# Channel gate and normed projections as one stage, a folded gate matrix, and the attention's end in another order

## The chip, the cores and the metric

The kernel runs on all 8 cores of one Trainium2 chip as one program. The metric is device time in microseconds (us) of the slowest core; the profiler records one execution. The engines of a core work side by side, each through its own instructions in order, and wait for one another by semaphores: TensorE (PE; PEld are its weight loads), VectorE (DVE), ScalarE (ACT), GpSimd (POOL), and SyncE (SP), which issues DMAs. POOL issues DMAs too.

## The reference

Input are four images of 192 channels and 56 x 56 pixels. Four layers follow each other; the change touches the end of the first, the second, and the beginning of the third.

```python
# layer 0: 7x7 window attention (6 heads), then a two-layer mixer
out = einsum('bnckhw,bnkhw->bnchw', patches, softmax(attn)).reshape(Bx, C, Hx, Wx)
out = _conv1x1(out, proj_w, proj_b)
x1 = shortcut + out
h = _conv1x1(x1, c1_w, c1_b)              # 192 -> 768 channels
h = gelu(h)
h = _conv1x1(h, c2_w, c2_b)               # 768 -> 192
x = x1 + h
# layer 1: channel gate
g = einsum('nchw,oc->nohw', x, wg1)       # 192 -> 32
g = relu(batch_norm(g)).mean(axis=(2, 3))
xg0 = (relu(tanh(g @ wg2.T + bg2)) + beta)[0]        # of image 0 alone
p_mid = round(xg0[:31] / xg0.sum() * c)   # borders between channel groups
filt = ...                                # 7x7 basis of the group of each channel
xp = x.reshape(n, c, 7, 8, 7, 8).mean(axis=(3, 5))
y = relu(batch_norm(sum(xp * filt) @ w1d[:, :, 1].T + b1d))
x = x * y[:, :, None, None] + x
# layer 2 begins: y = conv1x1(layernorm over channels of x, qkv_w, qkv_b)
```

## The kernel before

Each core holds two images, image 0, whose gate statistic every image needs, and its own (image 1 below). The 192 channels of both lie in three tiles of 128 partitions: tile 0 is image 0's channels 0 to 127, tile 1 has image 0's last 64 in its lower half and image 1's first 64 in its upper half, tile 2 is image 1's other 128. The program is a list of stages; each ends with its semaphores cleared and a barrier of all engines (L116, L117).

*window_attention* runs 12 heads (six of each image). SLOTS = 52 steps make a head's time, and each step names what an engine does for the head that is being convolved, for the one before (hb) and for the one before that (hs). So heads 10 and 11 end in steps with no convolution beside them. For a head, turn_back (L715) turns its weights into the bank pbt, ScalarE's back (L820) copies them; 16 selects (L735) spread them into bands, which band_of clips on VectorE (L1118) or ScalarE (L842); eight weighs (L752) multiply the bands by the values, in two halves; finish (L851) copies the result. There is one band buffer, which the second half's bands may take when the first half is weighed.

*mixer* runs 7 strips of 448 pixels of each image: project (output projection), expand (192 to 768 channels, 12 gelus on ScalarE, L1494), mix (768 to 192), and gate, which multiplies image 0's result by wg1 (L1458, L1459). Products of high precision are three products of rounded parts (L94, fp32r: high by high, low by high, high by low); others are plain fp32, two records each. Image 0's result of mix is used by the gate alone. On PE the strip's order is expand(s), project(s+1), gate(s−1), mix(s).

*channel_gate* is a chain of some 45 small instructions, each linked to the one before by a semaphore; TensorE does its small products (L1648 to L1668).

*window_inputs* scales x by the gate, norms it over channels and projects it in strips: bias products (L1895 to L1898) for the folded norm bias, then mean(0) (L101) with the averaging matrix gm, which holds the gate (L2006). POOL clears buffers (L1846 to L1849) and stores the borders of the outputs from their zeros.

Of the kernel before, what the change touches and what calls it, by code (L numbers as in the profile page):

```python
# [10 lines left out]
F32 = mybir.dt.float32  # L11
# [383 lines left out]
def window_attention(nc, qkvp, dm_wT, dm_b, rel_bias, sel, onehot, ident, att):  # L395

    with ExitStack() as ctx:
# [86 lines left out]
        back_evac = sem("b_back_evac")  # L484
        v_turned = sem("b_v_turned")
# [12 lines left out]
        LAST = SLOTS * (NH + 2)  # L498
# [136 lines left out]
        def _(pe):  # L635
# [68 lines left out]
            def turn_back(h, q):  # L704
# [5 lines left out]
                if 7 * h + q:  # L710
                    pe.wait_ge(back_evac, 7 * h + q)
                for dp in range(2):
                    for n in range(4):
                        o = 448 * dp + 112 * n
                        mm = pe.transpose(pbt[:, o:o + 112], px[:, 4 * q + n, 2 * dp:2 * dp + 2, :].rearrange("p d k -> p (d k)"), idb[0:112, 0:112])  # L715
                mm.then_inc(back_turned, 1)

            def select(h, x):
                hf, dp, c0 = groups(x)
                n = 16 * h + x  # L720
                if x == 0:
                    pe.wait_ge(back_evac, 7 * h + 4)
                if x == 8:
                    pe.wait_ge(back_evac, 7 * h + 7)
# [14 lines left out]
            def weigh(h, x):  # L739
# [9 lines left out]
                for d in range(4):  # L749
                    for g in range(ng):  # L750
# [3 lines left out]
                                       band[:, d, :, t, :, aa, :].rearrange("p c r i -> p r c i"), start=(d == 0), stop=(d == 3))  # L754
                mm.then_inc(weighted, 1)

            for slot in range(LAST):
# [13 lines left out]
                if hb is not None and hb % 4 == 0 and r in VT_AT:  # L771
                    turn_v(hb // 4, VT_AT.index(r))

        @block.scalar
        def _(a):
# [39 lines left out]
            def back(h, q):  # L815
                if q == 0 and h:
                    a.wait_ge(selected, 32 * h)
                a.wait_ge(back_turned, 7 * h + q + 1)
                for dp in range(2):
                    last = a.activation(at[:, dp, :, 8 * q:8 * q + 8, :],  # L820
                                        pbt[:, 448 * dp:448 * dp + 448].rearrange("p (n c i) -> p c n i", c=CL, i=NI), ACT.Copy)
# [12 lines left out]
            def band_of(h, x):  # L834
# [3 lines left out]
                if h or x >= 8:  # L838
                    a.wait_ge(weighted, 8 * h + 4 * (x // 8))
                for sl in range(2):  # L840
                    a.wait_ge(selected, 2 * (16 * h + x) + sl + 1)
                    a.activation(band[:, 2 * dp + sl, c0:c0 + 2, :, :, :, :].rearrange("p c t r a i -> p (c t r a i)"),  # L842
# [17 lines left out]
            for slot in range(LAST):  # L860
# [17 lines left out]
                if hb is not None and r == 15:  # L878
                    a.wait_ge(centred, 4 * hb + 4)
                    ptaps = taps_of(0, NT)  # L880
                    a.activation(ptaps, ptaps, ACT.Exp).then_inc(exp_done, 1)
                if hb is not None and r in (21, 29):
                    a.wait_ge(prob_ready if r == 21 else rest_ready, hb + 1)
                    if r == 21 and hb:
                        a.wait_ge(back_turned, 7 * hb)
                    o = 0 if r == 21 else 14
                    a.activation(px[:, :, :, o:o + 14].rearrange("p (t r) d k -> p t (r d) k", r=2),
                                 groups_of, ACT.Copy).then_inc(hi_ready if r == 21 else mid_ready, 1)
# [4 lines left out]
                if hb is not None and hb % 4 == 0 and r in VT_AT:  # L893
                    values(hb // 4, VT_AT.index(r))

        @block.vector
        def _(v):
# [212 lines left out]
            def band_of(h, x):  # L1110
# [3 lines left out]
                if h or x >= 8:  # L1114
                    v.wait_ge(weighted, 8 * h + 4 * (x // 8))
                for sl in range(2):
                    v.wait_ge(selected, 2 * (16 * h + x) + sl + 1)
                    v.tensor_scalar(band[:, 2 * dp + sl, c0:c0 + 2, :, :, :, :].rearrange("p c t r a i -> p (c t r a i)"),  # L1118
                                    selection(h, x)[0:124, sl, 0:392], 0.0, None, ALU.max).then_inc(band_vector, 1)

            for slot in range(LAST):
# [34 lines left out]
                if hb is not None and r == 31:  # L1156
                    low(hb)

# [68 lines left out]
def mixer(nc, x, att, proj_wT, c1_wT, c2_wT, vec, x1, xp, kept, later):  # L1227
# [3 lines left out]
    with ExitStack() as ctx:  # L1231
# [9 lines left out]
        gw = sb("c_gw", [128, 2, NF])  # L1241
# [6 lines left out]
        hid_hi, hid_lo = sb("c_hidh", [128, 6, 2, CH]), sb("c_hidl", [128, 6, 2, CH])  # L1248
        w1 = hid[:, :, :, :].rearrange("p a b n -> p (a b n)")[:, 0:3 * F].rearrange("p (t o) -> p t o", t=3)
        out = [sb(f"c_out{i}", [128, 3, 8, PW]) for i in range(2)]  # L1250
        act = sb("c_act", [NF, CH])
        pool_sum = sb("c_pool", [128, 3, 7, 7])
# [9 lines left out]
        gate_loaded = sem("c_gate_loaded")  # L1262
        kept_loaded = sem("c_kept_loaded")
        wide_set = sem("c_wide_set")
        in_loaded = [sem(f"c_in_loaded{i}") for i in range(2)]
# [20 lines left out]
        gate_product = sem("c_gate_product")  # L1286
# [2905 lines left out]
```

## Time and profile before

| what | us |
|---|---|
| three runs | 2357.4, 2240.98, 2287.35; median 2287.35 |
| profiled execution | 2249.27 |
| its span on the slowest core (core 2) | 2247.5 |
| spans of the eight cores | 2215.7 to 2247.5 |
| mean granted TensorE clock of the cores | 0.878 to 0.900 of full speed |

The engines' busy time over the span is 1792.3 us for PE (80%), 1530.0 for VectorE (68%), 976.6 for ScalarE (43%) and 555.7 for POOL (25%). These are means over stages with different limits, so the stretches of the edited places are read apart. Of the span the attention ends near 872, the mixer runs from 872 to 1114, the gate from 1114 to 1129, and the normed projections begin there. A granted clock of 0.50 is 1.2 GHz, 1.00 is 2.4 GHz.

### The profile page before, as it was taken

How to read it: one execution, taken by the hardware profiler on the slowest of the kernel's cores; microseconds unless marked ns; L12 is line 12 of the kernel's file. 1: busy time of each engine (PE TensorE's matmuls, PEld its weight loads, DVE VectorE, ACT ScalarE, POOL GpSimd, SP SyncE). 2: the span in 40 equal slices, each digit the busy share in tenths (PEclk: the TensorE clock that was granted, in tenths of full speed). 3: DMA queues.
4: the chain of work that ended last, by engine and by line, in shares of the span. 5: the costliest groups of instructions: out<-in, count | busy, mean ns of one | idle time of the engine just before them, and what ended most of it. 6: DMA issues, size and time to landing. Idle time of an engine off the chain costs nothing. (4 is left out here: it accounts for less than half of the span.)

```text
span 2247.5 us, 33968 instructions; the slowest of 8 cores (2215.7 to 2247.5 us)
## 1 busy us (share of the span) xinstructions
PE 1792.3 (80%) x13703; PEld 1114.0 (50%) x13703; DVE 1530.0 (68%) x1939; ACT 976.6 (43%) x1622; POOL 555.7 (25%) x405
## 2 busy tenths in 40 slices
PE   1934799999999985999778587578878895788885
PEld 1523778777777763766443454233333331344231
DVE  5329877887888853776443687652787464999883
ACT  1312365666666653222111344115541444766662
POOL 3007334444444500000032221330000101333440
PEclk9976778999999998999879799789989896787777
DMA  8992121112211003231035432420000224000003
GB/s 286 188 158 46 18 57 26 26 41 58 36 26 43 9 12 106 78 109 34 16 104 145 141 118 82 132 86 1 0 13 32 79 77 103 1 1 1 15 1 99
DMA packets 134253, 146.15 MB, mean 65 GB/s; under 512 B 77264, under 2 KB 127020, under 8 KB 133328
## 3 DMA queue, kind: packets, MB, share of 16 engines
q1 hardware_dynamic: 116784, 112.10, 18.9%
q0 software_dynamic: 6144, 20.03, 3.3%
q10 hardware_dynamic: 11168, 11.84, 2.8%
q8 instruction: 109, 1.79, 0.3%
q14 instruction: 48, 0.39, 0.1%
HBM read 89.19 MB, written 54.73 MB: 64 GB/s over the span
## 5 line engine op out<-in xcount | busy, mean ns | idle before, releaser
L94 PE MATMUL b_pc<-b_cuth,b_wdm 128*98 128x392 f32 x1248 | 418.4, 374 | 77.9 <-POOL b_wdm L619 48.9
L624 POOL TENSOR_TENSOR b_cutl<-b_cut,b_cuth 128x868 fp32r<-128x868 f32 x72 | 254.5, 3556 | 342.4 <-ACT b_cuth L793 342.4
L94 PEld LDWEIGHTS b_pc<-b_cuth,b_wdm 128*98 128x98 f32 x1248 | 217.4, 174 | 106.3 <-POOL b_wdm L619 62.2
L94 PE MATMUL b_pc<-b_cutl,b_wdm 128*98 128x392 f32 x624 | 222.4, 356 | 0.0
L842 ACT ACTIVATE b_band<-b_psel 124x392 f32<-124x392 f32 x320 | 141.6, 497 | 74.2 <-PE b_psel L735 70.2
L3805 DVE TENSOR_TENSOR_SCAN s_h<-s_da,s_h,s_pb 128x448 f32<-128x448 f32 (+1 forms) x126 | 134.3, 1107 | 0.5
L3844 POOL TENSOR_TENSOR s_dt<-s_dt,s_dtu 128x448 f32<-128x448 f32 x50 | 56.6, 1133 | 307.9 <-ACT s_dtu L3711 239.1
L820 ACT ACTIVATE b_at<-b_pbt 128x448 bf16<-128x448 bf16 x168 | 82.3, 546 | 80.0 <-PE b_pbt L715 79.9
L735 PE MATMUL b_psel<-b_at,b_sel 128*124 128x196 bf16 x704 | 101.8, 261 | 18.3 <-ACT b_band L842 12.5
L94 PEld LDWEIGHTS b_pc<-b_cutl,b_wdm 128*98 128x98 f32 x624 | 110.0, 176 | 5.2
L3605 PE MATMUL s_pd<-s_dtt,s_wd 48*128 48x448 f32 x100 | 86.4, 954 | 32.2 <-DVE s_dt L3825 16.7
L3787 DVE TENSOR_TENSOR s_pb<-s_dtu,s_pb 128x896 f32<-128x896 f32 (+1 forms) x75 | 79.6, 1062 | 38.8 <-PE s_pb L3625 37.4
L752 PE MATMUL b_po<-b_band,b_vt 124*32 124x112 f32 x2688 | 101.3, 277 | 0.8 <-DVE b_band L1118 0.8
L735 PEld LDWEIGHTS b_psel<-b_at,b_sel 128*124 128x124 bf16 x704 | 76.3, 139 | 44.5 <-ACT b_band L842 28.0
L1494 ACT ACTIVATE c_hid<-c_ph,c_vec 128x448 f32<-128x448 f32 x84 | 50.2, 633 | 109.5 <-PE c_ph L94 109.5
L2989 DVE SCALAR_TENSOR_TENSOR j_zc<-j_zt,kept_vec,j_zc 128x896 f32<-128x896 f32 x88 | 91.0, 1103 | 8.5 <-ACT j_zt L2930 8.5
L3723 ACT ACTIVATE s_da<-s_dt,s_vec 128x448 f32<-128x448 f32 (+1 forms) x150 | 89.7, 646 | 3.8 <-POOL s_dt L3844 3.4
L752 PEld LDWEIGHTS b_po<-b_band,b_vt 124*32 124x32 f32 x2688 | 78.2, 113 | 24.6 <-issue 23.3
L94 PE MATMUL c_ph<-c_xah,c_w 128*128 128x448 f32 (+1 forms) x336 | 83.5, 393 | 5.4 <-DVE c_xal L1505 5.4
L793 ACT ACTIVATE b_cuth<-b_cut 128x868 fp32r<-128x868 f32 x72 | 63.8, 938 | 53.6 <-DVE b_cut L969 33.8
L2508 PE MATMUL e_pc<-e_at,e_diag 128*128 128x448 f32 x144 | 56.1, 552 | 24.3 <-ACT e_at L2536 24.3
L3650 PE MATMUL s_py<-s_prod,s_idf 128*128 128x224 f32 (+1 forms) x176 | 63.2, 492 | 3.8 <-ACT s_yrow L3742 2.6
(687 smaller groups left out, 4256.7 us busy)
## 6 DMA issues: line engine op xcount, KB each, us to landing
b_qk<-mid_qkvp SPq DMA_DIRECT2D x48, 240.2 KB
a_seen<-in_x_all SPq DMA_DIRECT2D x6, 1568.0 KB, 12.0
d_vt<-mid_vd SPq DMA_DIRECT2D x60, 96.0 KB
mid_qkvp<-a_out SPq DMA_DIRECT2D x21, 248.0 KB, 12.0
mid_qkvp<-a_out ACTq DMA_DIRECT2D x21, 248.0 KB, 11.7
a_x<-in_x SPq DMA_DIRECT2D x7, 672.0 KB, 13.8
c_ain<-mid_att SPq DMA_DIRECT2D x7, 672.0 KB
c_xin<-in_x SPq DMA_DIRECT2D x7, 672.0 KB
```

Source lines behind the costliest of these rows:

```text
L94: mm = pe.matmul(dst, rounded(w[a]), rounded(x[b]), start=start and i == 0, stop=stop and i == 2)
L624: p.tensor_tensor(rounded(cut_lo[n % 2][:, c0:c1]), cut[n % 2][:, c0:c1], cut_hi[n % 2][:, c0:c1], ALU.subtract).then_inc(inputs_cut, 1)
L735: mm = pe.matmul(selection(h, x)[0:124, sl, (c - c0) * 196:(c - c0) * 196 + 196], selt[:, sl, c, :], at[:, dp, c, 28 * hf:28 * hf + 28, :] ...
L752: mm = pe.matmul(pO[32 * g:32 * g + 32, 112 * s:112 * s + 112], vt[:, 14 * hf + 4 * s + g + d, 32 * (h % 4):32 * (h % 4) + 32], band[:, d, ...
L793: a.activation(rounded(cut_hi[n % 2][:, c0:c1]), cut[n % 2][:, c0:c1], ACT.Copy).then_inc(inputs_rounded, 1)
L820: last = a.activation(at[:, dp, :, 8 * q:8 * q + 8, :], pbt[:, 448 * dp:448 * dp + 448].rearrange("p (n c i) -> p c n i", c=CL, i=NI), ACT ...
L842: a.activation(band[:, 2 * dp + sl, c0:c0 + 2, :, :, :, :].rearrange("p c t r a i -> p (c t r a i)"), selection(h, x)[0:124, sl, 0:392], A ...
L2989: v.scalar_tensor_tensor(dst, src, gw[:, t, k:k + 1], dst, ALU.mult, ALU.add).then_inc(tap_done, 1)
L3605: pe.matmul(img(pD[:, 0, 0:CH]), wd[:, k, 128 * u:128 * u + 128], src, start=True, stop=True).then_inc(step_done, 1)
L3723: last = a.activation(da[j % 4][:, e, 0:n], dt[g % RING][:, 0:n], ACT.Exp, scale=al[:, at:at + 1])
L3787: v.tensor_tensor(b, dtu[g % RING][:, 0:n].rearrange("p (o n) -> p o n", o=1).broadcast_to([128, 2, n]), b, ALU.mult).then_inc(b_used, 1)
L3805: v.tensor_tensor_scan(along(h[j % 4][:, e, 0:n]), along(da[j % 4][:, e, 0:n]), along(pB[j % 2][:, e, 0:n]), state, ALU.mult, ALU.add).the ...
```

## The change

1. In the mixer, mix no longer computes image 0's result. Since the gate needs only wg1 (x1 + W2 h + b2), fold_gate multiplies wg1 and W2 once into gate_w, 768 by 32 (padded to 64), and mix adds wg1·xa and gate_w·hidden of image 0 in the lower half of the bank whose upper half holds image 1's first 64 channels. ScalarE's relu reads that bank. VectorE rounds, adds and pools image 1 alone.
2. The gate's chain becomes part of window_inputs (gate_and_inputs), without a stage boundary between. The bias products stand on PE among the chain's products; the norm bias's widening (nbw) and the clearing of wd go from VectorE to POOL; everything POOL does starts with the stage.
3. At the attention's end, the last two heads (NEXT, FINAL) have an order written out on each engine. The second half's bands go to a second buffer (second_band), and head 11's turn_backs alternate between two banks, emptied by ScalarE (even) and VectorE (odd).

TensorE in the mixer, a strip's mix before, from the end of project (c_wp) through the gate (c_gw) to the products of hidden (c_hidh, c_hidl):

```order
2432 L1401 MATMUL c_po<-c_ain,c_wp 64x448
2433 L1402 MATMUL c_po<-c_ain,c_wp 64x448
2434 L1458 MATMUL c_ph<-c_out,c_gw 32x448
2435 L1459 MATMUL c_ph<-c_out,c_gw 32x448
2436 L94 MATMUL c_po<-c_hidh,c_w 128x448
2437 L94 MATMUL c_po<-c_hidl,c_w 128x448
...
2460 L94 MATMUL c_po<-c_hidh,c_w 128x448
2461 L1449 MATMUL c_po<-c_hid,c_w 64x448
2462 L1450 MATMUL c_po<-c_hid,c_w 64x448
```

And after the change:

```order
2463 L1550 MATMUL c_po<-c_ain,c_wp 64x448
2464 L1551 MATMUL c_po<-c_ain,c_wp 64x448
2465 L94 MATMUL c_po<-c_hidh,c_w 128x448
2466 L94 MATMUL c_po<-c_hidl,c_w 128x448
...
2477 L94 MATMUL c_po<-c_hidh,c_w 128x448
2478 L1609 MATMUL c_po<-c_xa,c_gw 64x448
2479 L1610 MATMUL c_po<-c_xa,c_gw 64x448
2480 L1612 MATMUL c_po<-c_hid,c_w 64x448
2481 L1613 MATMUL c_po<-c_hid,c_gate_w 64x448
```

The gate's products have gone behind the 18 products that are left, into the bank of the interleaved ones, and half of those now use gate_w.

TensorE in the gate's stage before; g_ names are the gate's, q_pb and q_pv take the bias products of the next stage, and the branches are the stage boundary:

```order
2909 L1648 MATMUL g_ps<-g_gm,near_gating 32x1
2910 L1650 MATMUL g_ps<-g_diag,g_ones 96x32
2911 L1653 MATMUL g_pg<-kept_idf,g_pick 32x96 x2
2912 L1657 MATMUL g_pf<-near_gating,g_pickT 96x49 x2
2913 L1662 MATMUL g_ps<-g_y,near_gating 96x1 x4
...
2919 L1597 UNCONDITIONAL_BRANCH
2920 L1887 UNCONDITIONAL_BRANCH
2921 L1895 MATMUL q_pb<-kept_vec,kept_q_w 128x1
2922 L1896 MATMUL q_pb<-kept_vec,kept_q_w 128x1
```

And after (eight more bias products in the place of the first dots):

```order
2868 L1958 MATMUL q_pb<-kept_vec,kept_q_w 128x1
2869 L1959 MATMUL q_pb<-kept_vec,kept_q_w 128x1
2870 L2013 MATMUL q_pa<-g_gm,near_gating 32x1
2871 L2015 MATMUL q_pa<-g_diag,g_ones 96x32
2872 L1958 MATMUL q_pb<-kept_vec,kept_q_w 64x1
...
2884 L2020 MATMUL q_pa<-kept_idf,g_pick 32x96 x2
2885 L2024 MATMUL q_pb<-near_gating,g_pickT 96x49 x2
2886 L2027 MATMUL q_pv<-kept_q_w,q_nbw 112x192
2887 L2031 MATMUL q_pa<-g_y,near_gating 96x1 x4
2888 L2034 MATMUL q_pv<-kept_q_w,q_nbw 112x192
```

The bias products have moved ahead of and between the gate's, and the boundary is gone.

TensorE at the attention's end before, from the last select of head 10 (b_sel) over the first four turn_backs of head 11 (b_px) and head 10's second weighing (b_band) to the first select of head 11:

```order
2268 L735 MATMUL b_pc<-b_at,b_sel 124x196 x4
2269 L715 MATMUL b_pbt<-b_idb,b_px 128x112 x16
2270 L752 MATMUL b_po<-b_band,b_vt 32x112 x32
2271 L715 MATMUL b_pbt<-b_idb,b_px 128x112 x8
2272 L752 MATMUL b_po<-b_band,b_vt 32x112 x24
2273 L735 MATMUL b_psel<-b_at,b_sel 124x196 x4
```

And after (b_cut, b_dq and b_dp are the memory of the second buffer, b_ptr the second bank):

```order
2257 L753 MATMUL b_pc<-b_at,b_sel 124x196 x4
2258 L770 MATMUL b_po<-b_cut,b_vt 32x112 x8
2259 L770 MATMUL b_po<-b_dq,b_vt 32x112 x4
2260 L770 MATMUL b_po<-b_dp,b_vt 32x112 x4
2261 L730 MATMUL b_pbt<-b_idb,b_px 128x112 x8
2262 L770 MATMUL b_po<-b_cut,b_vt 32x112 x8
...
2265 L730 MATMUL b_ptr<-b_idb,b_px 128x112 x8
...
2273 L730 MATMUL b_ptr<-b_idb,b_px 128x112 x8
2274 L730 MATMUL b_pbt<-b_idb,b_px 128x112 x8
2275 L753 MATMUL b_psel<-b_at,b_sel 124x196 x4
```

Each turn_back of head 11 now stands behind a quarter of the weighing, the banks alternate, and a fifth one has come ahead of the first select.

The core of the diff:

```diff
             def mix(s):
...
-                free(key, 0)
                 for k in range(6):
                     pe.wait_ge(hid_cut, 6 * s + k + 1)
-                    mm = product(pe, bank(key, 0)[:, 0:CH], w(k, slice(0, 128)), h(k, 0), k == 0, k == 5)
-                mm.then_inc(summed, 1)
-                free(key, 2)
-                for k in range(6):
-                    mm = product(pe, bank(key, 2)[:, 0:CH], w(k, slice(64, 192)), h(k, 1), k == 0, k == 5)
+                    mm = product(pe, bank(key, 2)[:, 0:CH], w(k), h(k), k == 0, k == 5)
                 mm.then_inc(summed, 1)
                 free(key, 1)
+                if s == 0:
+                    pe.wait_ge(fold_copied, 1)
+                both = bank(key, 1)
+                pe.matmul(both[lo, 0:CH], gw[lo, 1, :], xa[o][lo, 1, :], start=True, stop=False)
+                pe.matmul(both[lo, 0:CH], gw[:, 0, :], xa[o][:, 0, :], start=False, stop=False)
                 for k in range(6):
-                    pe.matmul(bank(key, 1)[lo, 0:CH], w2[:, k, 128:192], hid[:, k, 0, :], start=k == 0, stop=k == 5)
-                    mm = pe.matmul(bank(key, 1)[hi, 0:CH], w2[:, k, 0:64], hid[:, k, 1, :], start=k == 0, stop=k == 5)
+                    pe.matmul(both[hi, 0:CH], w2[:, k, 0:64], hid[:, k, 1, :], start=k == 0, stop=k == 5)
+                    mm = pe.matmul(both[lo, 0:CH], gate_w[:, k, :], hid[:, k, 0, :], start=False, stop=k == 5)
                 mm.then_inc(summed, 1)
...
             for s in range(NS2):
                 expand(s)
+                if s == 0:
+                    fold_gate()
                 if s + 1 < NS2:
                     project(s + 1)
-                if s:
-                    gate(s - 1)
                 mix(s)
-            gate(NS2 - 1)
...
             def free(key, t):
...
                 if k > 0:
                     pe.wait_ge(taken, k)
+                for s in range(NS2):
+                    if k - 1 == slot["mix", s] + 1:
+                        pe.wait_ge(gate_relu, s + 1)
...
             load(1)
+            sp.dma_start(contract[:, 0, :], c2_w[0:128, :]).then_inc(contract_loaded, 16)
+            sp.dma_start(contract[lo, 1, :], c2_w[128:C, :]).then_inc(contract_loaded, 16)
             sp.dma_start(w2[:, :, :], c2_wT.rearrange("(t p) o -> p t o", p=128)).then_inc(w2_loaded, 16)
...
+            def fold_gate():
...
+                for k in range(6):
+                    col, put = slice(128 * k, 128 * k + 128), slice(NF * k, NF * k + NF)
+                    pe.matmul(pg[:, put], contract[:, 0, col], gw[:, 0, 0:NF], start=True, stop=False)
+                    pe.matmul(pg[:, put], contract[lo, 1, col], gw[lo, 1, 0:NF], start=False, stop=True)
...
-def window_inputs(nc, x1, kept, qd, kd, vd):
+def gate_and_inputs(nc, xp, x1, kept, qd, kd, vd):
...
         @block.gpsimd
         def _(p):
+            for t in range(2):
+                last = p.tensor_copy(nbw[:, t, :], nb[:, t:t + 1].broadcast_to([128, 112]))
+            last.then_inc(wide_ready, 1)
+            p.memset(wd[:, :, :], 0.0).then_inc(wd_cleared, 1)
             p.memset(zero[:, :], 0.0).then_inc(zero_set, 1)
             for i in range(2):
                 p.memset(qo[i][:, :, :, :], 0.0).then_inc(cleared, 1)
...
-            v.memset(wd[:, :, :], 0.0)
-            for t in range(2):
-                last = v.tensor_copy(nbw[:, t, :], nb[:, t:t + 1].broadcast_to([128, 112]))
-            last.then_inc(consts, 1)
...
+        band_part = lambda h, hf, d: second_band[d] if h >= NEXT and hf else band[:, d, :, :, :, :, :]
+        turned_back = lambda q: ptr[0][:, :].bitcast(BF16) if q % 2 else pbt[:, :]
...
-            for slot in range(LAST):
+            for slot in range(STEADY):
```

## Rows read from the trace of the kernel before

**Rows 1.** The stretches view of core 2, the slowest: start:end, length, busy us (instructions).

```profile
core 2: us, PE busy (x) PEld busy (x) DVE busy (x) ACT busy (x) POOL busy (x), PEclk, DMA share, GB/s
815.00:872.00 57.00, 41.89 (x672) 34.17 (x670) 27.68 (x46) 31.10 (x63) 0.00 (x0) 0.88 0.05 13
...
917.00:1105.00 188.00, 188.00 (x972) 128.43 (x970) 124.59 (x156) 47.43 (x78) 7.70 (x14) 1.00 0.21 62
...
1114.00:1130.00 16.00, 5.08 (x32) 4.10 (x32) 7.69 (x44) 0.80 (x2) 0.54 (x1) 0.50 0.02 3
...
1142.00:1154.00 12.00, 7.84 (x14) 2.96 (x16) 6.04 (x18) 1.32 (x1) 2.83 (x5) 0.64 0.47 105
```

**Rows 2.** TensorE's own timeline in the mixer: start, length, engine, line, operation.

```profile
925.33 0.59 PE L1449 MATMUL c_po<-c_hid,c_w 128*64 128x448 f32 x1
...
929.99 0.47 PE L94 MATMUL c_ph<-c_xah,c_w 128*128 128x448 f32 x1
...
942.19 0.36 PE L94 MATMUL c_po<-c_ainh,c_wp 128*128 128x448 f32 x1
...
945.95 0.95 PE L1458 MATMUL c_ph<-c_out,c_gw 128*32 128x448 f32 x2
...
947.72 0.48 PE L94 MATMUL c_po<-c_hidh,c_w 128*128 128x448 f32 x1
...
955.12 0.59 PE L1449 MATMUL c_po<-c_hid,c_w 128*64 128x448 f32 x1
```

**Rows 3.** ScalarE's timeline at the end of one mixer strip.

```profile
941.79 1.24 ACT L1494 ACTIVATE c_hid<-c_ph,c_vec 128x448 f32<-128x448 f32 x2 [0.25 <-PE c_ph L94]
947.83 0.72 ACT L1484 ACTIVATE c_act<-c_ph,near_g_s 32x448 f32<-32x448 f32 x1 [4.81 <-PE c_ph L1459]
```

**Rows 4.** One line of a later stage: twelve small fp32 products, minimum/median/maximum, first and last start.

```profile
L2750 PE MATMUL j_p<-kept_vec,kept_j_w x12: 250/260/271, 1508.5 to 1511.7; 128*128 128x1 f32 x12
```

**Rows 5.** The timeline of the gate stage, first and last start of its chain.

```profile
1114.37 0.34 SPq L1643 DMA_DIRECT2D g_xps<-mid_xp  x1
...
1116.03 0.26 PE L1648 MATMUL g_ps<-g_gm,near_gating 32*32 32x1 f32 x2 [8.24 <-DVE g_gm L1696]
...
1121.73 0.50 PE L1653 MATMUL g_pg<-kept_idf,g_pick 96*32 96x96 f32 x2 [4.08 <-DVE g_pick L1720]
...
1124.70 1.44 PE L1662 MATMUL g_ps<-g_y,near_gating 96*96 96x1 f32 x8 [1.09 <-DVE g_y L1729]
...
1127.02 1.48 PE L1668 MATMUL g_pg<-g_yo,kept_idf 96*96 96x1 f32 x14 [0.88 <-DVE g_yo L1733]
1128.54 0.16 DVE L1735 COPY kept_gt<-g_pg 128x3 f32<-128x3 f32 x1 [1.57 <-PE g_pg L1668]
```

**Rows 6.** The timeline of the start of the next stage.

```profile
1129.46 1.05 POOL L1846 MEMSET q_zero<- 128x1152 f32 x1 [20.81 <-POOLq L117]
...
1129.75 2.26 DVE L2006 TENSOR_SCALAR q_gm<-q_m,kept_gt 128x128 f32<-128x128 f32 x3
...
1133.48 0.59 PE L1895 MATMUL q_pb<-kept_vec,kept_q_w 128*128 128x1 f32 x2 [4.97 <-DVE q_nbw L2010]
...
1134.64 1.33 POOL L1849 MEMSET q_ko<- 128x1488 f32 x1
...
1139.98 0.98 PE L1897 MATMUL q_pv<-kept_q_w,q_nbw 128*112 128x192 f32 x2
...
1141.81 1.86 PE L101 MATMUL q_pa<-q_xs,q_gm 128*128 128x448 f32 x2
```

**Rows 7.** VectorE's timeline in the attention's start.

```profile
184.02 0.36 DVE L926 TENSOR_SCALAR b_band<-b_band 128x392 f32<-128x392 f32 x1
```

**Rows 8.** TensorE's timeline at the end of the attention.

```profile
841.01 0.95 PE L715 MATMUL b_pbt<-b_idb,b_px 112*128 112x112 bf16 x8
...
850.19 0.55 PE L735 MATMUL b_psel<-b_at,b_sel 128*124 128x196 bf16 x4 [1.07 <-ACT b_at L820]
...
867.04 3.50 PE L752 MATMUL b_po<-b_band,b_vt 124*32 124x112 f32 x112 [0.78 <-DVE b_band L1118]
```

More of the change, by code:

```diff
@@ L772, in _ @@
                     turn_v(hb // 4, VT_AT.index(r))
+            select(NEXT, 0)
+            turn_back(NEXT, 4)
+            turn(FINAL, 0)
+            turn(FINAL, 1)
+            select(NEXT, 1)
+            turn_back(NEXT, 5)
+            turn(FINAL, 2)
+            select(NEXT, 2)
+            turn(FINAL, 3)
+            turn_back(NEXT, 6)
+            for x in range(3, 9):
+                select(NEXT, x)
+            for i in range(4):
+                weigh(NEXT, i)
+                select(NEXT, 9 + i)
+            for x in range(13, 16):
+                select(NEXT, x)
+            for i in range(4):
+                weigh(NEXT, 4 + i)
+                turn_back(FINAL, i)
+            turn_back(FINAL, 4)
+            select(FINAL, 0)
+            select(FINAL, 1)
+            turn_back(FINAL, 5)
+            select(FINAL, 2)
+            turn_back(FINAL, 6)
+            for x in range(3, 9):
+                select(FINAL, x)
+            for i in range(4):
+                weigh(FINAL, i)
+                select(FINAL, 9 + i)
+            for x in range(13, 16):
+                select(FINAL, x)
+            for i in range(4, 8):
+                weigh(FINAL, i)
         @block.scalar
@@ L878, in _ @@
                 if hb is not None and r == 15:
[L879 to L888, printed above, removed]
+                    exponentials(hb)
+                if hb is not None and r == 21:
+                    high(hb)
+                if hb is not None and r == 29:
+                    middle(hb)
                 if hb is not None and r - 1 in BACK_AT[0:4]:
@@ L1224, in gate_tensors, with mixer @@
     return near
[L1227 removed]
+def mixer(nc, x, att, proj_wT, c1_wT, c2_wT, c2_w, vec, x1, xp, kept, later):
     with ExitStack() as ctx:
@@ new lines, in _ @@
+            v.tensor_copy(pickT[:, 1, :], pg[1][0:NF, 0:G]).then_inc(pick_copied, 1)
+            v.wait_ge(sums_loaded, 16)
+            v.wait_ge(filt_ready, 1)
+            for g in range(2):
+                link(v.tensor_tensor(prod[:, g, :], xps[:, g, :], pf[g][0:G, 0:49], ALU.mult))
+            link(v.tensor_reduce(y0[:, :, 0], prod[:, :, :], AX.X, ALU.add))
+            v.tensor_scalar(y0[:, :, :], y0[:, :, :], 1.0 / 64, None, ALU.mult).then_inc(y0_ready, 1)
+            v.wait_ge(y1_ready, 1)
```

501 lines of the change are left out of this document (301 added, 200 removed).

## The prediction

> **What bounds the kernel now.** I read the stretches view first, then TensorE's timeline in the three places that are edited. The profiled execution took 2249.27 us, its slowest core 2247.5, so 1.8 us lie around the span; the median of the three runs, 2287.35, stands 1.7% above it. The sum below is made against 2249.27.
>
> In the mixer's steady part, 917 to 1105, TensorE is busy for all of its 188.00 us at granted clock 1.00, VectorE for 124.59 and ScalarE for 47.43 [rows 1]: an operation taken off TensorE there is time gained. Around the channel gate it is the reverse: from 1114 to 1130 TensorE does 5.08 us of work at clock 0.50 and VectorE 7.69 us in 44 small instructions [rows 1], a chain in which each waits for the one before. At the attention's end, 815 to 872, TensorE is idle for 57 − 41.89 = 15.1 us at clock 0.88 [rows 1], between steps that wait for copies.
>
> **Part 1, the mixer.** One strip of mix is 36 products, from 947.72 to 955.12, 7.40 us, then twelve interleaved pairs (an fp32 product shows as two records) from 925.33 to 929.99, 4.66 us [rows 2]. The change drops 18 of the 36: −3.70. It drops the separate gate, 945.95 to 947.72: −1.77 [rows 2]. It adds two fp32 products in the low half of the shared bank, four records; by the spacing of the pairs, 4.66/12 = 0.39, that is 1.5 us, by the gate's own rows 1.77. I take 1.5, since they stand in the same bank and stream. The six pairs stay pairs. So a strip gains 3.97.
>
> gate(s−1) stood ahead of mix(s) in strips 1 to 6; the one after mix(6) lay beside pooling and store. Strips 1 to 6 give −3.70 − 1.77 + 1.5 = −3.97 each, strip 0 −3.70 + 1.5 = −2.20. Against this, fold_gate runs once, between expand(0) and project(1): twelve fp32 products of 32 columns, so mostly weight loading. The nearest rows have one column: twelve records of L2750, six products, start between 1508.5 and 1511.7 with six of L2751 between them [rows 4]; with the last pair that is 3.7 us for twelve products, and 4.1 with the two tiny ones of the bias. At the end one pooling less stands against a store in two DMAs instead of one: 0. The sum is −6 × 3.97 − 2.20 + 4.1 = **−21.9**. Bounds: −17 (two products at 1.77 each strip, fold_gate's weights late by 3 us behind 576 KB of new loads) and −26 (fold_gate hidden by a wait for the first strip's rounding).
>
> What covers the rest: rounding on VectorE halves, and VectorE has 63 of 188 us idle. The relu of strip s−1 moves nowhere in ScalarE's order, but now mix(s) waits for its bank. It stands behind the twelve gelus of strip s: the last of them ends 941.79 + 1.24 = 943.03, the relu takes 0.72 [rows 3], so 943.75; project ends at 945.95 [rows 2]. The wait is covered by 2.2 us.
>
> **Part 2, the merged stage.** Before, the gate's stage starts at 1114.37, its chain ends with the copy at 1128.70 [rows 5], and the first product that needs the gate, mean(0), starts at 1141.81 after a stage boundary, the bias products (from 1133.48) and their wait for the copies of the norm's bias [rows 6]. After, mean(0) comes at the chain's end plus the scaled averaging matrix: 1114.37 + 14.33 + 0.75 (three tensor_scalars at about 0.25, an estimate under the 0.36 of one three times as wide [rows 7]). The bias products stand in PE's row among the chain's: four ahead of the first, about 2.1 us (a quarter of the sixteen between 1133.48 and 1139.98, larger ones [rows 6]) against 1.66 until 1116.03, so +0.5; twelve ahead of the transposes, some 4.5 us, in a gap of 4.08 [rows 5] that the lock below widens, +0; the two halves of the wide one, 0.98 each [rows 6], in gaps of 1.09 [rows 5] and about as much, +0.1.
>
> The price is on VectorE. POOL's queue, which before ran beside the bias products, now starts with the chain: five memsets from 1129.46 to 1134.64 + 1.33, 6.5 us [rows 6], and the copies and the clearing that leave VectorE, some 0.9 by their sizes. Beside those memsets three tensor_scalars of 128 columns took 2.26 us [rows 6]; one three times as wide took 0.36 with POOL idle [rows 7]. So a tensor_scalar waits while POOL works. The chain has 13 tensor_scalars or copies ahead of its transposes; its first such, at the gate's mean, comes some 1.5 us after the start (TensorE waits for it until 1116.03 [rows 5]). In the 6 us of POOL work left then, the chain would have run some 2 to 2.5 us, so I take +4; bounds 0 and 7.4. mean(0) then starts at 1114.37 + 14.33 + 0.5 + 4 + 0.1 + 0.75 = 1134.05: **−7.8**, bounds −11.8 and −4. On SP's queue the load of the pooled sums goes ahead of the four of x1, 0.34 us [rows 5]; both are issued 15 us earlier than x1 was, and mean(0) found x1 there 12.4 us after its stage's start [rows 6], so they cost nothing.
>
> The Trainium skill (SBUF — State Buffer, Who interferes with whom) says that copy, cast and tensor_scalar in their two-port modes and a GpSimd instruction lock each other out fully, whoever issues first. The rows on 2.26 and 0.36 agree. By that rule tensor_tensor, reduce and scan of the chain, with a memset beside, would not wait, and the sum would stay; with every instruction of the chain taken into the lock it is the second rival.
>
> **Part 3, the attention's end.** From the first turn_back of head 11 to its first select are 9.18 us, the last 1.07 of them a wait for ScalarE's copy of the only bank [rows 8]. After, the work there is one weighing pass of 112 records, 3.50 at the later clock, and five turn_backs of 0.95 [rows 8], or half that at twice the clock, in two banks that two engines empty: 6.0 to 8.3 us. I take 6.0, −3.2, as the chain of copies is halved. From that select to the end of the last weighing, 867.04 + 3.50, are 20.35 us [rows 8]. The work is sixteen selects of four records at 0.55, two turn_backs and two weighing passes of 3.50: 16.8 to 17.7, with both halves' buffers apart; I take −2.3, as the last pass still waits for the last copies (0.78 [rows 8]). Together **−5.5**. Bounds: −1 (the clock stays low and VectorE's and ScalarE's queues, in order, put copies ahead of bands) and −9 (three fifths of the 15.1 idle).
>
> **Sum.** −21.9 − 7.8 − 5.5 = −35.2: 2249.27 − 35.2 = **2214 us**, −1.6%. About 2% is what a measurement of this kernel can tell from no change.
>
> **The rivals.**
> *All three at their good ends.* No lock on VectorE, full clock in the attention's end, two gate products at little cost: −24 − 11.8 − 9 = −44.8, 2204.5, right at 2%. For it: TensorE is the full bound in the mixer. Against: the lock is in the rows.
> *The lock holds the chain through all of POOL's queue.* For it: POOL's work is there from the chain's first instruction on. Against: parts of the chain are not tensor_scalars. +7.4 instead of 4: 2217.
> *TensorE's clock.* It was 0.64 from 1142 to 1154, with 7.84 us of products [rows 1], after 8 us of bias products right ahead. In the changed stage these are scattered through the chain, TensorE stands idle ahead of mean(0), and as much work may run at the lower level, 1.2 GHz, for one strip more: up to +7.8, 2222.
> *The reorder of the attention's end gives nothing*, since the bands are paced by VectorE and ScalarE, not by TensorE's order: 2219.
> *Slower: mix(s) waits for the relu in each strip.* If ScalarE's relu lands later than project(s+1) on PE, the wait is paid six times. The cover is 2.2 us; from there each us costs 6 us, and the change turns slower than before when the relu is 2.2 + 35.2/6 = 8.1 us later than the rows say: a strip's gelus would have to run behind expand by that. At 8.5 us: 2252. Against: the last gelu ends 0.8 us after expand.
> *It doesn't do what it says:* gate_w and w2 products in the two halves of the bank run one after the other. Then six products of 0.39 × 2 are added to each of seven strips, +33, 2247. Against: the pairs of before run in the two halves now [rows 2].
>
> **How the numbers follow.** Forecast 0.45; good ends 0.2; full lock 0.12; clock 0.08; nothing from the attention 0.1; relu 0.02; halves in turn 0.03. The forecast and the middle three lie between 2214 and 2222. The lower end of the range is the good end less 0.4%, by which the fastest of the three runs lies under the profiled execution: 2196. The upper one is the forecast with the 1.7% by which the median of the runs lies over it: 2252; it takes in every rival. Faster by over 2% needs the good ends and a little more: 0.18. Slower by over 2% would need two of the costly rivals at once: 0.03. Within 2%: 0.79.
>
> **What would show it.** Right: strips on TensorE some 4 us shorter, the mixer's steady part still all busy; mean(0) some 20 us after the stage's start; tensor_scalars of the chain of 0.5 to 1.5 us instead of 0.2; select of head 11 about 6 us after its first turn_back. Wrong: TensorE waiting ahead of mix for ScalarE, chain instructions all short, strips of the merged stage at clock 0.50 beyond the first, or a late first strip behind the new loads.

## The result, and the profile after

The changed kernel took 2215.36 us (median of 11 runs) against 2241.92 before (11 runs). The ratio is 0.9897, 95% interval 0.988 to 0.9914; it and all ratios below are of undisturbed runs alone. Run again beside the experiments it was 0.990 (0.9868 to 0.9932). So the kernel is faster by about 23 us, 1.0%, within the 2% that count as no change. The forecast was 2214 us, from −35.2 us.

The level was met and the size was not, and both have to be told. The profiled execution that the sum started from, 2249.27 us, lies 11 us above the median of the runs that the ratio uses, 2238. Two further profiles of it gave the slowest core 2243.7 and 2245.3 us of span; the cores' mean lies between 2229.7 and 2232.1 in all three. A single slow stage of one core sets the slowest core, and it is another one each time: in the first profile core 2's attention took 724.8 us where the cores' mean is 717.1. The profiled run of the changed kernel has such a core too, a span of 2229.8 us where the mean is 2205.5.

A table of stages is steadier than any single core. I took the first DMA on SyncE's timeline as each stage's start, and the mean over the eight cores and over three profiles of each kernel:

| stage | before, us | after, us | difference |
|---|---|---|---|
| up to the attention | 150.9 | 151.4 | +0.5 |
| attention | 715.9 | 709.4 | −6.5 |
| mixer | 235.2 | 216.0 | −19.2 |
| gate and window_inputs | 124.4 | 119.1 | −5.3 |
| window_strips | 170.0 | 169.4 | −0.6 |
| detail filter to scan inputs | 453.4 | 453.5 | +0.1 |
| scans | 336.9 | 338.0 | +1.1 |
| scan outputs | 43.9 | 45.1 | +1.2 |
| sum | 2230.6 | 2201.9 | −28.7 |

The three edited places give −31, the rest +2. Where both kernels were run side by side, the cores' mean falls by 25.0 us and the slowest core by 23.1 (means of 8 and 11 runs); over all the timed runs with recorded spans, 19 and 40 of them, by 26.9 and 26.2.

The stretches view of the changed kernel's slowest core, core 2; the rows answer to [rows 1]:

```profile
core 2: us, PE busy (x) PEld busy (x) DVE busy (x) ACT busy (x) POOL busy (x), PEclk, DMA share, GB/s
802.00:858.50 56.50, 45.60 (x723) 36.51 (x719) 29.94 (x52) 31.05 (x63) 0.00 (x0) 0.91 0.07 16
905.00:1070.00 165.00, 165.00 (x844) 108.71 (x845) 94.04 (x145) 46.70 (x78) 7.72 (x14) 0.98 0.22 71
1081.70:1102.80 21.10, 13.35 (x68) 11.27 (x69) 13.58 (x45) 2.82 (x3) 15.77 (x20) 0.50 0.67 203
1102.80:1114.00 11.20, 7.02 (x11) 2.75 (x12) 5.85 (x17) 1.32 (x1) 0.00 (x0) 0.50 0.00 0
1114.00:1130.00 16.00, 14.20 (x50) 5.71 (x51) 6.10 (x11) 4.77 (x6) 0.79 (x1) 0.94 0.12 43
```

The mixer's steady part is still all TensorE, 165.00 of 165.00 us: no wait for the relu, and VectorE has fallen from 124.59 of 188 us to 94.04 of 165. The merged stage's chain, 1081.7 to 1102.8, holds 13.35 us of TensorE at clock 0.50, where 21.1 us now replace the 27.4 between the gate's start and mean(0) before. TensorE's idle time at the attention's end fell from 15.1 to 10.9 us.

TensorE's timeline at the attention's end, answering to [rows 8] (L730 is turn_back, L753 select, L770 weigh), from the last select of head 10:

```profile
830.56 0.50 PE L753 MATMUL b_pc<-b_at,b_sel 128*124 128x196 bf16 x4
831.99 0.63 PE L770 MATMUL b_po<-b_cut,b_vt 124*32 124x112 f32 x16 [0.94 <-DVE b_dp L1223]
...
832.97 0.57 PE L730 MATMUL b_pbt<-b_idb,b_px 112*128 112x112 bf16 x8
...
834.46 0.57 PE L730 MATMUL b_ptr<-b_idb,b_px 112*128 112x112 bf16 x8
...
835.95 0.57 PE L730 MATMUL b_pbt<-b_idb,b_px 112*128 112x112 bf16 x8
...
837.41 0.57 PE L730 MATMUL b_ptr<-b_idb,b_px 112*128 112x112 bf16 x8
837.81 0.56 PE L730 MATMUL b_pbt<-b_idb,b_px 112*128 112x112 bf16 x8
838.93 0.52 PE L753 MATMUL b_psel<-b_at,b_sel 128*124 128x196 bf16 x4 [0.56 <-issue]
...
853.74 0.63 PE L770 MATMUL b_po<-b_cut,b_vt 124*32 124x112 f32 x16 [0.91 <-DVE b_dp L1223]
```

The turn_backs come every 1.5 us in two banks, and the first select follows the first turn_back by 5.96 us, against 9.18. The wait of 1.07 for ScalarE's copy ahead of it is gone (0.56 of idle time is left, for which the profile names no cause); the last weighing still waits 0.91 for the last band. But the first turn_back is not the same mark in both kernels. In the changed one a wait of 0.94 and a quarter of the weighing stand between it and the last select of head 10, which it follows by 2.41 us. Before, it followed that select (L735), which has this line, by 0.65:

```profile
840.36 0.86 PE L735 MATMUL b_pc<-b_at,b_sel 128*124 128x196 bf16 x4
```

From the last select of head 10 to the first of head 11 are 8.37 us, against 9.83.

The mixer, one product of the gate per strip, for the period; then the fold and project(1) behind it:

```profile
941.49 0.96 PE L1609 MATMUL c_po<-c_xa,c_gw 64*64 64x448 f32 x2
...
943.18 0.54 PE L1613 MATMUL c_po<-c_hid,c_gate_w 128*64 128x448 f32 x1
943.19 0.54 PE L1612 MATMUL c_po<-c_hid,c_w 128*64 128x448 f32 x1
...
946.94 0.92 PE L1613 MATMUL c_po<-c_hid,c_gate_w 128*64 128x448 f32 x2
947.78 0.47 PE L94 MATMUL c_ph<-c_xah,c_w 128*128 128x448 f32 x1
...
967.55 0.96 PE L1609 MATMUL c_po<-c_xa,c_gw 64*64 64x448 f32 x2
```

```profile
900.53 0.30 PE L1589 MATMUL c_ph<-c_gw,c_contract 128*128 128x32 f32 x2
...
904.87 0.26 PE L1592 MATMUL c_ph<-c_vec,c_gw 64*32 64x1 f32 x2
...
906.35 1.70 PE L1546 MATMUL c_po<-c_ain,c_wd 128*128 128x448 f32 x2
```

A strip takes 26.06 us on this core, against 29.79 from [rows 2], so 3.73 less; the median of the cores is 3.70. The products with gate_w (L1613) and w2 (L1612) run as pairs, two records starting together. But the first of the two new products runs alone for 0.89 us, from 941.49 to 942.38, and so the last one with gate_w is left alone, for 0.84 from 946.94: the shared bank takes 6.29 us, where the twelve pairs of before took 4.66. The fold takes 4.3 us. Behind it the fp32 pair of project takes 1.70 us, where in a later strip it takes 0.91: project(1) runs at half the clock. The granted clock is 1.00 from 900.5 to 902.5, in the fold, and 0.50 from 905.06 to 910.5, behind it.

The merged stage's timeline, answering to [rows 5] and [rows 6]:

```profile
1081.80 0.56 PE L1958 MATMUL q_pb<-kept_vec,kept_q_w 128*128 128x1 f32 x2 [7.49 <-PEq L117]
...
1083.47 1.34 POOL L1914 MEMSET q_qo<- 128x1488 f32 x1
1083.60 0.14 DVE L2120 TENSOR_SCALAR g_gm<-g_gm 32x1 f32<-32x1 f32 x1
...
1083.82 0.26 PE L2013 MATMUL q_pa<-g_gm,near_gating 32*32 32x1 f32 x2
...
1084.65 4.03 DVE L2123 TENSOR_SCALAR g_diag<-kept_idf,g_gm 32x32 f32<-32x32 f32 x1
...
1087.31 1.34 POOL L1915 MEMSET q_ko<- 128x1488 f32 x1
...
1088.73 0.53 PE L2015 MATMUL q_pa<-g_diag,g_ones 32*96 32x32 f32 x2 [4.65 <-DVE g_diag L2123]
...
1091.17 2.99 POOL L1922 DMA_DIRECT2D mid_vd<-q_zero  x2
...
1091.62 1.06 DVE L2137 TENSOR_SCALAR g_ge<-g_prm,near_gating 96x33 f32<-96x33 f32 x1
...
1102.82 1.83 PE L101 MATMUL q_pa<-q_xs,q_gm 128*128 128x448 f32 x2 [1.06 <-DVE q_gm L2163]
```

diag, the instruction of L2123, 32 columns wide, takes 4.03 us in place of 0.23. It starts at 1084.65 and ends when the last of the four clearings of the outputs' buffers on POOL does, at 1087.31 + 1.34. The one-column instruction at 1083.60 takes 0.14 beside the same clearings. Later, beside POOL's DMA issues, the pair at 1091.62 takes up to 1.06 where it took 0.24. In the kernel before, VectorE's instructions beside these clearings were slow too, but on the core of [rows 6] none for longer than one of them lasts: the copy of L2010 took 1.43 us, from 1132.00 to 1133.43, beside the clearing of L1849 from 1131.88 to 1133.35. Why they got through at the end of one clearing, and diag did not, stays open.

### The profile page after: what moved, and what is told of

The parts are those of the page before. It is cut to its first block and busy times, and to the rows that moved or that the text cites. A ratio compares the mean times of both kernels' runs of the same rounds, so it can differ in the third digit from the quotient of the medians.

```text
span 2229.8 us, 33742 instructions; the slowest of 8 cores (2185.3 to 2229.8 us)
## 1 busy us (share of the span) xinstructions
PE 1796.8 (81%) x13605; PEld 1089.5 (49%) x13605; DVE 1500.6 (67%) x1930; ACT 975.2 (44%) x1617; POOL 557.7 (25%) x411
## 3 DMA queue, kind: packets, MB, share of 16 engines
q8 instruction: 108, 1.77, 0.3%
## 5 line engine op out<-in xcount | busy, mean ns | idle before, releaser
L94 PE MATMUL b_pc<-b_cuth,b_wdm 128*98 128x392 f32 x1248 | 409.9, 367 | 80.2 <-POOL b_wdm L624 49.3
L94 PEld LDWEIGHTS b_pc<-b_cuth,b_wdm 128*98 128x98 f32 x1248 | 210.1, 168 | 109.5 <-POOL b_wdm L624 62.7
L94 PE MATMUL b_pc<-b_cutl,b_wdm 128*98 128x392 f32 x624 | 217.9, 349 | 0.0
L753 PE MATMUL b_psel<-b_at,b_sel 128*124 128x196 bf16 x704 | 98.2, 254 | 16.6 <-ACT b_band L902 13.7
L753 PEld LDWEIGHTS b_psel<-b_at,b_sel 128*124 128x124 bf16 x704 | 73.6, 135 | 43.2 <-ACT b_band L902 30.9
L770 PE MATMUL b_po<-b_band,b_vt 124*32 124x112 f32 x2464 | 93.1, 274 | 0.8 <-issue 0.8
L770 PEld LDWEIGHTS b_po<-b_band,b_vt 124*32 124x32 f32 x2464 | 70.0, 111 | 24.6 <-issue 23.9
L94 PE MATMUL a_ps<-a_xhi,a_wf 128*128 128x448 f32 (+1 forms) x224 | 62.8, 417 | 4.1 <-DVE a_xlo L329 4.1
```

The lines of the kernel that those rows point to most:

```text
L94: mm = pe.matmul(dst, rounded(w[a]), rounded(x[b]), start=start and i == 0, stop=stop and i == 2)
L753: mm = pe.matmul(selection(h, x)[0:124, sl, (c - c0) * 196:(c - c0) * 196 + 196], selt[:, sl, c, :], at[:, dp, c, 28 * hf:28 * hf + 28, :] ...
L770: mm = pe.matmul(pO[32 * g:32 * g + 32, 112 * s:112 * s + 112], vt[:, 14 * hf + 4 * s + g + d, 32 * (h % 4):32 * (h % 4) + 32], band_part( ...
```

## The experiments

Each part alone, in the kernel before; the cuts of code show the calls alone. The first, the new mixer:

```diff
-    mixer(..., a["c2_wT"], a["mix_vec"], ...)          # mixer of before
+    mixer(..., a["c2_wT"], a["c2_w"], a["mix_vec"], ...)   # mixer of after
     channel_gate(nc, s["xp"], near)                    # as before
```

> The kernel before with the new mixer alone (folded gate matrix; the gate and the projections stay two stages, the attention's end stays). If the parts add: the mixer stage, 235.3 us before as the median over the eight cores, becomes about 214.2 as in the changed kernel, the gate and projections behind it stay at 124.2, and the time ratio is about 0.991. Rival, the parts lean on each other: the mixer shrinks by clearly less than 21, or the two stages behind it grow by over 1 us, since the gate's result or the store comes later.

Measured 0.9901 (0.9884 to 0.9918). The mixer took 215.3 us as the median of the cores (235.3), the two stages behind it 124.2 as before. The parts do not lean on each other here.

```diff
-    channel_gate(nc, s["xp"], near)
...
-    window_inputs(nc, s["x1"], kept, s["qd"], s["kd"], s["vd"])
+    gate_and_inputs(nc, s["xp"], s["x1"], near, s["qd"], s["kd"], s["vd"])
```

> The kernel before with the merged gate and projections alone. If the parts add: gate and projections take 119.3 us in place of 124.2 (median over the cores), every other stage stays, and the ratio is about 0.998. The diag instruction of the gate's chain takes 4.0 us in place of 0.23 here too, since POOL's four clearings run beside it. Rival: without the new mixer ahead the merged stage gives the forecast 7.8, because the wait behind POOL depends on what the mixer left on POOL's queue.

Measured 0.9965 (0.9951 to 0.998); the merged stage took 117.9 us, 6.3 less. diag, from its timeline:

```profile
1110.11 4.04 DVE L2103 TENSOR_SCALAR g_diag<-kept_idf,g_gm 32x32 f32<-32x32 f32 x1
```

The same 4 us: the wait is made inside the stage, not left over by the mixer.

```diff
-    window_attention(...)   # of before
+    window_attention(...)   # of after, nothing else changed
```

> The kernel before with the attention's end alone. If the parts add: from the last convolution to the next stage 55.1 us in place of 60.3 on every core (3.2 from between the first turn_back and the first select of head 11, 2.0 behind it), all other stages as before, ratio about 0.998. Rival: the convolutions ahead of it become faster too (652.9 against 655.4 in the two profiles), then the attention loses 7 us or more and the ratio is 0.996.

Measured 0.9978 (0.994 to 1.0017), which alone says nothing. The timelines do: from the last convolution to the next stage 54.8 us as the median of the cores, 54.6 to 55.2 on all of them, against 60.3 (59.9 to 62.0 in three profiles of before). The convolutions ahead took 652.5, and in further profiles of before 652.9 and 653.9, so the 655.4 of the first was scatter and no part of the gain. The gain has three parts, as medians of the cores: 25.6 us from the last convolution to the last select of head 10 became 23.1, 9.4 from there to the first select of head 11 became 8.1, and 25.6 behind it became 23.6.

The product of the three ratios is 0.9845, the whole was 0.990. The changed kernel again, with five rounds:

> The changed kernel once more, beside the others of this call. The three parts alone came to 0.9901, 0.9965 and 0.9978, product 0.9845; the whole change was measured at 0.9897 (0.988 to 0.9914). If the parts add and the difference is the scatter of the slowest core, the ratio comes out between 0.983 and 0.989 and the stage medians as in the first profile (mixer 214, gate and projections 118 to 119, attention's end 55). Rival: something of the whole gives back 0.5% (some 11 us), then it is 0.989 to 0.991 and a stage that no part touches is longer than before on most cores.

It came out at 0.990, the rival's figure. But the three ratios of the parts share one set of runs of before, with a median of 2243.1 us, where the whole change stood against 2238 and 2237.0. A before that stands 5 us higher counts three times in the product, 0.7% in all, and the gap is 0.55%. By stages the parts do add: the mixer takes 216.1 us alone and 216.0 in the whole (means of the cores), the attention's end 54.8 and 55.1. Three more profiles were to tell whether a stage that no part touches gives something back:

> The kernel before once more, one look, for a second profile. By stages the three edited places lost 29 to 31 us, the mean of the cores' spans 25.5 and the slowest core 23 to 24. If the scan stage and the last one, which no part touches, are longer in the changed kernel because of the change (337 to 338 against 335.5 us, 45 against 44.0 in one profile of before, at a lower clock on TensorE), this profile shows about 335.5 and 44.0 again. Rival, one profile is one draw: it shows 336.5 or more, as the kernels with one part alone did (336.2 to 337.4), and 44.5 or more.

> The same once more: a third profile of the kernel before, with the same two expectations for the scan stage and the last stage, and for the convolutions of the attention (655.4 us as the median of the cores in the first profile, 652.5 to 653.9 in the other kernels; if that profile was a slow draw, about 653 here).

> The changed kernel, a third profile for the same comparison: scan stage 337 to 338 if the change lengthens it, anything from 335 to 339 if it is scatter.

The scan stage took 335.5, 337.7 and 337.4 us in the three profiles of before and 337.2, 338.3 and 338.6 in those of after: the first profile was a low draw, and the change, if any, is 1 us. The last stage took 43.8 to 44.0 before and 44.9 to 45.5 after, 1.2 us more in the mean. The kernels with the mixer or the attention alone show that too (45.2, 44.9), the one with the merged stage alone does not (43.4). What lengthens it stays open. Of the 8 us between the −31 of the edited stages and the −23 of the slowest core 1.2 are thus shown in the last stage, and another 1 may lie in the scans. The slowest core stands 12 to 13 us above the mean of the cores in both kernels, so that gap is no part of the change; and its own fall comes out between 23 and 26 us by which runs of before it is set against. I can't assign the rest more closely.

**POOL behind the gate.** One wait more in the changed kernel, so that nothing on POOL but the first two small steps, the widening and the clearing of wd, runs beside the chain:

```diff
             p.memset(wd[:, :, :], 0.0).then_inc(wd_cleared, 1)
+            p.wait_ge(gates_ready, 1)
             p.memset(zero[:, :], 0.0).then_inc(zero_set, 1)
```

> The changed kernel with one wait more: POOL begins to clear its buffers and to store the borders only when the gate is done (the widening of the norm's bias and the clearing of wd stay at the stage's start). Lock theory (VectorE's small instructions wait while POOL clears): diag falls from 4.03 to 0.23, the chain from 20.2 to about 14.8, mean(0) starts 5.4 earlier, and the merged stage falls from 119.3 to 113 to 115. Clock theory on top: TensorE then has no idle 4.6 us in the chain, so the products of mean(0) run at the higher level sooner and the time from mean(0) to moment(0), 9.2 us, falls below 8.6. Rival (the clearing is needed in time): the stores of the projections wait for the cleared buffers, or VectorE's folding of the weights waits for POOL instead, and the stage falls by less than 2 us.

> The changed kernel with POOL's clearing behind the gate again, for an interval: its merged stage is 112.7 to 113.2 us in two kernels against 119.4. If the 6.5 us reach the slowest core, the ratio to before is 0.984 to 0.988, against 0.990 for the changed kernel. Rival: they are lost in the scatter of the cores, 0.989 or more.

Measured 0.9861 (0.9812 to 0.991), and the second time 0.9858 (0.9824 to 0.9892). The timeline of the second:

```profile
1079.46 0.34 SPq L1894 DMA_DIRECT2D g_xps<-mid_xp  x1
...
1082.35 0.23 DVE L2124 TENSOR_SCALAR g_diag<-kept_idf,g_gm 32x32 f32<-32x32 f32 x1
...
1095.28 1.06 POOL L1913 MEMSET q_zero<- 128x1152 f32 x1 [15.04 <-DVE q_gm L2164]
...
1095.37 1.83 PE L101 MATMUL q_pa<-q_xs,q_gm 128*128 128x448 f32 x2 [1.06 <-DVE q_gm L2164]
```

diag is back at 0.23, and mean(0) starts 15.9 us after the stage does, not 21.1. The stage takes 112.9 us, 6.5 less than in the changed kernel. Of that 5.15 are in the chain, the lock (3.80 at diag, 1.35 behind it). The other 1.4 lie behind mean(0): from there to the next stage are 98.2 to 98.4 us in the three profiles of the changed kernel (medians of the cores), 96.7 to 96.9 in those of before, 96.8 and 97.0 here. The idle 4.65 us of TensorE at diag, which might keep mean(0) at the lower clock for longer, are not shown to be the cause. The kernel with the merged stage alone and the one with the fold spread, below, have the same wait at diag and take 96.8 and 97.0. From mean(0) to moment(0), the averaging of the squares that follows, are 9.2 us in the changed kernel, 8.4 to 8.7 before, 8.45 and 8.85 here; but 9.3 in the kernel with the mixer alone, which has no such wait. What costs the 1.4 stays open. The intervals of the ratios overlap that of the changed kernel; what shows the gain is the stage, 112.5 to 114.2 us on the cores of these two profiles and 117.7 to 120.5 on those of the three of the changed kernel. The cleared buffers come in time.

**The fold, spread.** In the changed kernel, fold_gate's fourteen products stand one by one between the eighteen wide ones of mix(0):

```diff
-                    fold_gate()
...
                 for k in range(6):
...
+                        mm = pe.matmul(bank(key, 2)[:, 0:CH], ...)
+                        if between:
+                            between.pop(0)()
```

> The changed kernel with the fourteen products of the gate fold placed one by one between the eighteen wide products of the first mix, in place of in a row ahead of project(1); VectorE takes the result behind the next strip's sums. Clock theory: the fold in a row costs its 4.2 us and 1.8 more, because project(1) behind it runs at the lower level (5.5 us in place of 3.7). Spread, project(1) takes 3.7 again, the first mix grows by 1 to 4 us, and the mixer falls from 214 to 210 to 212. Rival: project(1) is slow for another reason (its rounded input comes late), then it stays at 5.5 and the mixer gains at most 2. Second rival: the spread products cost as much between wide ones as in a row, and the wait for VectorE's copy comes on top: mixer 214 or more.

Measured 0.9896 (0.9867 to 0.9924), and the mixer 216.7 us, no gain. project(1) took 3.76 us on every core, against 5.5 behind the fold in a row: that part was the clock. But mix(0) took 15.4 us on six cores, against 10.1, and 18.5 on two, where its last part ran at the lower clock (0.50 from 902.2 to 908.6 on core 1). TensorE's timeline on one core:

```profile
904.64 0.47 PE L1612 MATMUL c_po<-c_hidh,c_w 128*128 128x448 f32 x1
904.95 0.30 PE L1585 MATMUL c_ph<-c_gw,c_contract 128*128 128x32 f32 x2
905.09 0.45 PE L1612 MATMUL c_po<-c_hidh,c_w 128*128 128x448 f32 x1
905.47 0.41 PE L1585 MATMUL c_ph<-c_gw,c_contract 64*128 64x32 f32 x2
905.81 0.47 PE L1612 MATMUL c_po<-c_hidl,c_w 128*128 128x448 f32 x1
```

From one wide product to the next are 0.45 and 0.72 us with a small one between, and 0.20 without: a small product's two loads of 128 columns of weights, 0.19 us each, aren't all hidden by the wide one ahead. Of the first small product's loads one starts beside it, at 904.75, and one behind, at 904.95; of the second's both start late, at 905.47 and 905.58. The second rival is right in this cost; its wait for VectorE's copy does not show, as TensorE is busy for all of 904.64 to 920.00.

> The changed kernel with both edits: POOL's clearing behind the gate, and the fold spread through the first mix. If both savings add: merged stage 112.7, mixer 210 to 212, some 9 us under the changed kernel by stages, ratio to before 0.980 to 0.985. Rival: the mixer's saving is lost in the wait for the first strips' data, then it is as with POOL's clearing alone, 0.984 to 0.988.

With POOL behind the gate as well, the ratio is 0.9877 (0.9843 to 0.9911), the merged stage 113.2 us and the mixer 216.0: nothing beyond POOL's part.

**The fold ahead of expand(0)**, where TensorE waits for VectorE, on top of POOL behind the gate. Its result goes through a bank of project, and project(1) waits for the copy (this and POOL's wait are not shown):

```diff
             project(0)
+            fold_gate()
             for s in range(NS2):
                 expand(s)
-                if s == 0:
-                    fold_gate()
```

> POOL's clearing behind the gate, and the gate fold moved ahead of expand(0), where TensorE stands idle for some 4 us until VectorE has rounded the first strip; its result goes through a bank that project(1) takes later. Theory (the fold costs 4.2 us in a row and 1.7 more in project(1), because TensorE falls to the lower level): in the idle gap the fold costs 0 to 2 us, project(1) takes 3.7, the mixer falls from 216 (mean of the cores) to 211 to 213, and the ratio to before from 0.986 to 0.983 or 0.984. Rival: the fold's 576 KB land so late that expand(0) waits for the fold; then the mixer gains under 1.5 us, and the ratio stays at 0.986.

Measured 0.9843 (0.9796 to 0.9889), the same as without it. The mixer took 217.7 us, 2 more. The first and the last pair of the fold on one core:

```profile
876.66 0.61 PE L1590 MATMUL c_po<-c_gw,c_contract 128*128 128x32 f32 x2 [2.36 <-issue]
...
882.83 0.63 PE L1591 MATMUL c_po<-c_gw,c_contract 64*128 64x32 f32 x2
```

TensorE is idle for 2.36 us ahead of it (2.4 to 5.5 on the eight cores). The profile names no cause; the next transfer in SyncE's queue behind the fold's weights landed at 878.11, so a wait for the weights is likely and not shown. The fold runs at a granted clock of 0.50, 7.1 us from its first product to expand(0) for 4.2, and expand(0) starts 6.7 us later, counted from project(0). project(1) is at 3.76. This is the rival's outcome: expand(0) now waits for the fold. So the fold costs 5 to 7 us in each of the three places, and the version that stands is the changed kernel with POOL behind the gate, 0.986.

## Why the prediction was right, and where it missed

The direction and the range held; the sum was −35.2 us and the stages gave −31, the slowest core −23.

*The attention's end.* −5.5 forecast, −5.5 measured from the last convolution to the next stage (60.6 to 55.1, medians of the cores over three profiles; the rest of the table's −6.5 lies in the convolutions ahead, whose mean over the cores is 653.0 to 656.5 us in the profiles of before). The total is right, and its largest term is not. Between the first turn_back and the first select of head 11 3.2 were forecast and 3.3 found, but two of these are the mark that moved: the first turn_back now comes 2.16 us behind the last select of head 10, in place of 0.16, counted from that select's last record, since a wait and a quarter of the weighing went ahead of it. From that select to the first of head 11 the gain is 1.3 (9.4 to 8.1). The step that failed is "I take 6.0, −3.2, as the chain of copies is halved", with the whole weighing counted behind the first turn_back. Another 2.3 came from the last steps of head 10 (25.6 to 23.4 from the last convolution to its last select), for which the sum had no term. Behind the first select 2.3 were forecast and 2.0 found. That the sum of the three agrees is luck.

*The mixer.* −21.9 forecast, −19.2 measured. The term "1.5 us for two fp32 products in the shared bank" was mis-sized: each strip lost 3.70, not 3.97, so the two cost the 1.77 of the gate's own rows, the other end of the bound. They did not stream in a pair: the first ran alone, and left the last product of the bank alone. The fold's own 4.1 was 4.24. What no step had is project(1) at half clock behind the fold, 5.50 us for 3.76. What lies behind the sixth strip and ahead of expand(0) gave some 1.2 where 0 was set.

*The merged stage.* mean(0) was to start 7.8 us earlier and did so by 6.4. The step that failed is "I take +4" for VectorE's wait: it cost 5.45 (3.80 at diag, 1.65 up to the transposes, the products of L2020 that turn the chain's result; there POOL issues DMAs). The 0.5 of the four bias products ahead was 0.41, but VectorE, which in this stage first fills the averaging matrix, came to that point 0.38 later too. The other bias products cost nothing, as said; with POOL behind the gate 0.30 of the 1.65 is left. Behind mean(0) another 1.4 us were lost, from a cause that stays open; the rival of TensorE's clock had up to 7.8. I had put the lock on each tensor_scalar in turn, 0.5 to 1.5 us for each, and given the chain credit for running between; the trace shows one instruction shut out through three whole clearings. In its mechanism the rival of the whole queue was nearer, while its 7.4 was no nearer to 5.45 than 4.

The Trainium skill (SBUF — State Buffer, Who interferes with whom) says that between GpSimd and an instruction of VectorE in a two-port mode the one that issues first has the shared ports for its whole instruction and the other fully blocks. The trace agrees that the wait is complete, but not that it lasts for one instruction: in 4.03 us three clearings of 1.34 followed one another on POOL while diag waited. And tensor_scalars of one column, 0.14 and 0.20 us beside clearings, did not wait.

*What the sum was set against.* Its base stood 11 us over the median of the runs that the ratio uses, and the sum gained 12 too much against the slowest core's 23. That 2215 is near 2214 is luck to that extent: the two errors cancel.

The rivals on the relu and on the halves in turn are refuted: TensorE is busy for all of the steady part, the products of the two halves start together, and mix takes 10.10 us, about 3.70 for its 18 products, 1.77 for the two new ones and 4.66 for the pairs. The good ends did not come, since the lock was there.

## What to carry to other kernels

Work that moves to an idle engine takes with it what that engine shares: before placing POOL's clearing beside a chain of small VectorE instructions, look in the trace for one that is slow beside POOL, and let its price reach from one of POOL's instructions (up to 1.4 us here) to the whole run of them (4.03). The short products in a row cost twice here, in their own time and in the clock of what followed. When steps change places, measure a gain between marks that the change does not move, as the last select of head 10 and not the first turn_back of head 11. Where one core of eight decides the time, forecast the difference from stages averaged over the cores, and the level from the median run, not from the profiled one.

## What the runs showed that was not expected

- A VectorE tensor_scalar of 32 columns waited 4.03 us through three POOL clearings, one of a single column not at all (0.14 us).
- Fourteen fp32 products of 32 columns cost 4.24 us in a row and 1.74 in project(1) behind, 5.3 spread between wide products (8.4 on two of the eight cores), and 7.1 where TensorE had been idle before.
